# Two reorderings in the attention stage of a fused block: the keys' low halves on VectorE, the landmark products on GpSimd

**Profile.** How to read it: one execution, slowest core, us unless ns; L and a number is a source line. 1 busy time by engine, 2 the same in 40 slices (tenths; PEclk the granted TensorE clock), 3 DMA queues, 4 the chain that set the end, 5 groups by cost and what they waited for, 6 DMA issues and landing times. The chain is left out here.

```text
span 1748.3 us, 34876 instructions
## 1 busy us (share of the span) xinstructions
PE 1627.8 (93%) x11116; PEld 1584.2 (91%) x11116; DVE 1383.3 (79%) x4362; ACT 837.3 (48%) x1680; POOL 427.8 (24%) x534
## 2 busy tenths in 40 slices
PE   1599999999999999998599999999999999999997
PEld 1499999999999999998499999999999999999997
DVE  2588888888888988887678888889888887677673
ACT  1467667766667676666233323333333333333331
POOL 1344444443443444343200101101011010010100
PEclk9999999999999999999799999999999999999999
DMA  4211122221222221201200111101111011010110
GB/s 120 82 58 53 55 68 68 71 68 44 61 68 71 68 62 43 86 26 57 66 29 29 56 40 52 55 28 55 53 33 55 28 55 58 28 55 32 51 37 20
DMA packets 73659, 93.67 MB, mean 54 GB/s; under 512 B 32318, under 2 KB 51712, under 8 KB 73568
## 3 DMA queue, kind: packets, MB, share of 16 engines
q1 hardware_dynamic: 71616, 91.05, 17.1%
q10 hardware_dynamic: 1952, 1.66, 0.4%
HBM read 53.30 MB, written 39.39 MB: 53 GB/s over the span
## 5 line engine op out<-in xcount | busy, mean ns | idle before, releaser
L406 PE MATMUL bank<-w,b_hid 128*128 128x284 f32 x2304 | 324.2, 297 | 0.2 <-DVE b_hid L1714 0.2
L406 PE MATMUL bank<-b_xt,w 128*128 128x384 f32 x1536 | 318.6, 343 | 0.0
L406 PEld LDWEIGHTS bank<-w,b_hid 128*128 128x128 f32 x2304 | 309.0, 189 | 0.6 <-DVE b_hid L1714 0.4
L406 PEld LDWEIGHTS bank<-b_xt,w 128*128 128x128 f32 x1536 | 269.0, 190 | 0.0
L1635 ACT ACTIVATE b_hid<-bank 128x384 fp32r<-128x384 f32 x256 | 126.0, 492 | 260.8 <-PE bank L1570 260.8
L1669 POOL TENSOR_TENSOR b_yy<-b_yl,bz 128x272 f32<-128x272 f32 x32 | 23.2, 725 | 683.0 <-DMA b_yl<-y_spill 683.0
L1714 DVE SCALAR_TENSOR_TENSOR b_hid<-bank,b_hid 128x384 fp32r<-128x384 f32 x256 | 142.1, 555 | 23.4 <-ACT b_hid L1635 22.1
L915 POOL TENSOR_TENSOR a_ks<-a_kw,a_ks 128x400 fp32r<-128x400 f32 x64 | 102.7, 1605 | 166.8 <-ACT a_ks L834 166.8
L662 PE MATMUL bank<-a_ew,a_ek 128*128 128x256 f32 x512 | 118.9, 386 | 15.8 <-ACT a_ek L785 15.8
L1065 DVE TENSOR_SCALAR a_ck<-bank,a_ln 128x384 f32<-128x384 f32 (+1 forms) x128 | 79.0, 622 | 58.5 <-PE bank L732 58.5
L662 PEld LDWEIGHTS bank<-a_ew,a_ek 128*128 128x128 f32 x512 | 96.8, 194 | 29.1 <-ACT a_ek L785 16.5
(11 more groups left out here) (214 smaller groups left out, 3909.0 us busy)
## 6 DMA issues: line engine op xcount, KB each, us to landing
a_x<-in_x SPq DMA_DIRECT2D x64, 256.0 KB, 3.9
h_spill<-a_h SPq DMA_DIRECT2D x32, 384.0 KB, 4.2
pq_spill<-a_pq SPq DMA_DIRECT2D x32, 384.0 KB, 4.1
b_pq<-pq_spill SPq DMA_DIRECT2D x32, 384.0 KB, 3.4
b_h<-h_spill SPq DMA_DIRECT2D x32, 384.0 KB, 3.8
out<-b_out SPq DMA_DIRECT2D x32, 384.0 KB, 2.5
a_h<-in_txt SPq DMA_DIRECT2D x32, 128.0 KB, 2.1
a_pk<-in_w SPq DMA_DIRECT2D x1, 568.0 KB, 3.7
```

The costliest lines, as they stand in the source:

```text
L406: mm = pe.matmul(out, a, b, start=start and n == 0, stop=stop and n == len(passes) - 1)
```

**Old kernel.**

- time, median of 3 runs: 1752.45 us (1750.6 to 1753.89)
- profiled execution, its own time / its span: 1750.11 us / 1748.3 us
- TensorE matmuls busy, 400 to 500 us: 97.92 us of 100
- VectorE busy, 400 to 500 us / 500 to 600 us: 85.56 / 88.00 us of 100
- ScalarE busy, 400 to 500 us: 68.20 us of 100
- GpSimd busy, 400 to 500 us: 44.19 us of 100
- granted TensorE clock, 100 to 800 us: 1.00

**Reference program.**

```python
h = concat([tok_layer(x), txt], axis=1)                # 32 x 384 x 256
query = layernorm(h)
Q, K, V = heads(query @ Wq.T + bq), heads(query @ Wk.T + bk), heads(query @ Wv.T + bv)   # 16 heads of 16
L = K[:, :, landmark_idx, :]
C_Q = max(|Q|^2 + |L|^2 - 2 Q.L, 0)
C_K = max(|K|^2 + |L|^2 - 2 K.L, 0)
W   = exp(-C_K[landmarks] / temperature) + REG * I
Z   = exp(-C_K / temperature)^T @ V
out = exp(-C_Q / temperature) @ solve(W, Z) / norm     # then an output projection and a feed-forward layer
```

**Modification.** The remainder of the keys' square is split in two steps on GpSimd, one for each half of the model's 256 columns, and the landmark products are put between them. On VectorE the two steps that take the keys' low half go ahead of the low half of `x` (`low_x`) and of the statistics of the sample before (`stats_before`); before, they stood behind these.

```diff
-            def low_square(stage):
+            def low_square(stage, *halves):
                 whole, square, used = (KW, KS, "ck") if stage == "ak" else (QW, QS, "cq")
 
                 def step(x):
-                    for i in range(2):
+                    for i in halves:
                         po.wait_ge(square_high[stage].sem, square_high[stage].upto(x, i))
...
-            stages = [(3, affine), (5, system), (4, low_square("ak")), (4, landmarks), (4, low_square("aq"))]
+            stages = [(3, affine), (5, system), (4, low_square("ak", 0)), (4, landmarks), (4, low_square("ak", 1)),
+                      (4, low_square("aq", 0, 1))]
...
             opening = [(2, v_exp_k(0)), (2, v_exp_k(1))]
+            near = [(1, low_x), (2, stats_before, 1), (4, low("ak", 0)), (4, low("ak", 1))]
             if CH == 2:
+                near = near[2:] + near[:2]
...
-                (5, take_turned), (4, low_xt), (2, inverse(0)), (2, inverse(1)), (2, y), (1, low_x), (2, stats_before, 1),
-                (4, low("ak", 0)), (4, low("ak", 1)), rest[0], (4, low("aq", 0)), rest[1], (4, low("aq", 1)),
+                (5, take_turned), (4, low_xt), (2, inverse(0)), (2, inverse(1)), (2, y)] + near + [
+                rest[0], (4, low("aq", 0)), rest[1], (4, low("aq", 1)),
```

**Estimate beforehand.** TensorE was taken to bound the first phase. Removing its landmark wait (recorded 13.8 to 17.4 us; 17 to 23 us over 32 turns), with part perhaps given back, was put at 16.5 us, giving 1736 us, range 1730 to 1747 us.

**Effect.** The edit saved 0.83% of the run time.

The changed kernel took 1738.18 us (median of 4, 1736.06 to 1739.47) against 1753.17 us for the kernel before on the same chip: a ratio of 0.9917, 95% interval 0.9898 to 0.9935, so 15.0 us faster. The forecast was 1736 us.

What follows compares the result with a forecast made beforehand.

Steps and rivals of the forecast that it cites:

- TensorE bounds the phase, and its one regular wait is for the landmark operand: First phase: TensorE busy about 98 of 100 us; weight loads of the key distances idle 0.73 us, matmuls 0.53 us.
- The products would end 0.4 to 2.5 us before TensorE needs them: GpSimd's landmark products end near 507.5 us, or 509.6 us if blocked by low x; TensorE falls idle at 510.0 us.
- So the whole wait goes: TensorE ahead of the key distances: the whole landmark-operand wait vanishes, recorded as 13.8 to 17.4 us.
- Nothing is added: the low half of x and the statistics slip by 1.2 us, and the same work follows: VectorE behind the keys' low half: the two steps come 1.2 us later, with no work added.
- Part would be given back at VectorE's product of exp(k): VectorE's second product ends no earlier, at 516.42 us; TensorE would want it some 0.6 us sooner; part may be lost.
- One sum for both halves of the change: VectorE's and GpSimd's reorderings together: one gain of 16.5 us, giving 1736 us.
- The sum: 16.5 us: Whole kernel: recorded waits 13.8 to 17.4 us, or 17 to 23 us over 32 turns; 16.5 us taken.
- The way to slower: VectorE, 88% busy, becomes the bound: VectorE steps stretched or waiting: half of the turns lose 0.3 us, about 1757 us; chance of slower 0.07.
- The earlier wait for ScalarE's squares: VectorE at the keys' low half: could cost 0.6 us a turn beyond its slack at the query distances.

**Why the prediction was right.**

The main cause is shown: in every steady turn TensorE waited 0.73 us for the landmark operand, that operand waited for the keys' low half, and the low half stood behind two other steps on VectorE. With the keys' low half moved forward on VectorE alone, the kernel took 1743.45 us against 1753.34 us (ratio 0.9940, 0.9920 to 0.9960); with the landmark products moved forward on GpSimd alone it took 1754.9 us (ratio 1.0013, 0.9997 to 1.0029).

- *TensorE bounds the phase, and its one regular wait is for the landmark operand.* Right. The wait was 0.73 us of weight loads in a turn of 23.97 us, and the turn fell to 23.51 us once it was gone.
- *The products would end 0.4 to 2.5 us before TensorE needs them.* Right, at the late end: GpSimd got almost nothing done while VectorE took the low half of x, so that four products took 3.53 us instead of 1.71 us, and they were ready 0.45 us early (503.10 against 503.55 us).
- *So the whole wait goes.* The wait for the landmark operand went; the gain of its whole length did not come, and here the forecast failed. The two key distances write to banks (parts of TensorE's output memory) that hold the query projection, and VectorE frees these when it takes the queries' low half. Now that moment sets the start: 0.10 us are lost ahead of the first distance and 0.23 us ahead of the second. With the queries' low half moved forward too, both gaps vanished, the turn fell by another 0.32 us to 23.19 us, and the kernel took 1732.95 us against 1753.34 us. The forecast looked at the operands of the waiting step but not at who frees its output bank.
- *Nothing is added: the low half of x and the statistics slip by 1.2 us, and the same work follows.* Not quite. They slip by 1.35 us, since VectorE stands idle for 0.16 us between the keys' two low halves until ScalarE's second square is done, and the queries' low halves come 0.21 and 0.23 us later in the turn than before. That makes up the larger part of the new bank wait; some 0.1 us of it (an estimate) had been hidden behind the landmark wait.
- *Part would be given back at VectorE's product of exp(k).* Something was given back, but elsewhere, at the banks. In the changed kernel that product delays no weight load between 130 and 750 us. With the queries' low half moved forward as well it does, 2.2 us over eight turns.
- *One sum for both halves of the change.* The forecast did not separate them. GpSimd's half is worth nothing alone, and on top of VectorE's order it takes 0.13 us off the turn (23.64 to 23.51 us): without it a square remainder on GpSimd is in flight when VectorE starts on the low half of x, that step takes 2.17 instead of 2.03 us, and the query banks are freed later by as much. Over the 28 full turns that is some 4 us, an estimate from the turns; the medians differ by 5 us, but their intervals overlap.
- *The sum: 16.5 us.* Measured: 15.0 us by the medians, 12.1 us of it in 26 steady turns at 0.46 us. The forecast took 0.53 to 0.73 us per turn over 32 turns, 17 to 23 us, and a discount for the product of exp(k). The term that it mis-sized is the gain per turn: 0.73 us less the bank wait of 0.33 us is 0.40 us, and the other 0.06 us are not placed. That the time came within some 2 us of the forecast is partly luck: a discount made for a wait that did not come stood in for one that was not foreseen, and 4 us of the difference of the medians do not show in the profiled executions.
- *The way to slower: VectorE, 88% busy, becomes the bound.* It did not. The earlier wait for ScalarE's squares, which the forecast named here, came to the 0.16 us above. VectorE's idle time ahead of the distances went from 34.0 to 30.2 us between 300 and 700 us, so most of its slack is still there, although its release of the query banks now costs TensorE 0.33 us in each turn.

That such a wait was left could not be seen in the matmul rows. The busy time of the engines from 300 to 700 us (stretch, length, then busy us and instructions of TensorE's matmuls, its weight loads, VectorE, ScalarE and GpSimd, then TensorE's granted clock, DMA share and GB/s), in the kernel before:

```profile
300.00:700.00 400.00, 391.65 (x2603) 377.01 (x2602) 342.05 (x925) 278.88 (x521) 170.39 (x232) 1.00 0.21 61
```

in the changed kernel:

```profile
300.00:700.00 400.00, 400.00 (x2656) 382.94 (x2654) 345.15 (x962) 283.05 (x527) 183.31 (x238) 1.00 0.22 64
```

and with the queries' low half moved as well:

```profile
300.00:700.00 400.00, 400.00 (x2696) 386.93 (x2694) 347.58 (x970) 286.58 (x533) 186.78 (x244) 1.00 0.23 65
```

By their modelled ends the matmuls fill all 400 us in both of the last two, at the full granted clock, yet the last kernel gets 40 more of them done; the weight loads rise from 382.94 to 386.93 us. The Trainium skill, "Perfetto Trace Analysis", section "Identifying the Most-Contended Engine", says that matmul busy time is a poor measure of the room left and names the busy share of weight loads as one of two measures to use instead. The trace agrees.

**What to carry to other kernels.**

When a change takes away the wait that comes last, look at every condition of the waiting step, the release of its output bank included, and find which of them ends next: the gain is the distance to that one, not the whole wait. Work out where that next condition lies after the change, since steps that are moved forward push others back (here by some 0.2 us). Test the two halves of a reordering on two engines one by one; here one half carried about 10 us, and the other was worth nothing without it. On a TensorE that shows no idle time, look for what is left in the gaps of the weight loads and in the time of a turn.

**What the runs showed of the hardware.**

VectorE's subtraction with both inputs in SBUF (64x1024, the low half of x; SBUF is the on-chip memory that holds the operands) and GpSimd's products hold each other up. In the changed kernel a landmark product took 0.47 us in the median and up to 2.29 us beside that subtraction. The other way, started while a GpSimd subtraction was in flight with 0.36 us of its recorded 1.04 us to go, the VectorE subtraction took 2.17 us instead of 2.03 us.

A small VectorE step shows the effect in that direction more strongly. It is an elementwise step on 128x34 with two inputs in SBUF, and it comes while GpSimd takes a remainder of the squares, of 1.0 us. Its shortest, median and longest time (ns) in the kernel before, with GpSimd's order alone, and with the queries' low half moved as well:

```profile
L1102 DVE TENSOR_TENSOR a_zv<-a_bvz,a_z x32: 195/960/973, 127.2 to 842.5; 128x34 f32<-128x34 f32 x32
L1103 DVE TENSOR_TENSOR a_zv<-a_bvz,a_z x32: 184/1001/1014, 126.1 to 843.9; 128x34 f32<-128x34 f32 x32
L1103 DVE TENSOR_TENSOR a_zv<-a_bvz,a_z x32: 195/362/928, 130.2 to 827.4; 128x34 f32<-128x34 f32 x32
```

With no GpSimd step beside it, it took 0.195 us. In the steady turns of all five kernels it ended 0.05 to 0.06 us after the GpSimd step that was running when it started, however much of that was still to go: it does not start later in the profile, it only looks longer.

The Trainium skill, "SBUF — State Buffer", section "SBUF: two separate sides", says that VectorE, in an operation with two SBUF inputs, and a GpSimd operation that reads SBUF take a shared pair of ports as an exclusive lock, and that whichever comes second is blocked for the whole instruction of the first. The stretched product and the stretched small step agree with that. The last part of a GpSimd record seems to hold nothing up any more: the small step ended 0.05 us behind the record though it takes 0.195 us alone, so some 0.14 us of the record's end did not block it (an estimate from these two numbers), and the 0.14 us that the large subtraction lost are 0.22 us less than the recorded overlap of 0.36 us. GpSimd's recorded spans are rough, so no run here tells whether the lock or the record is shorter.

From the end of a VectorE step that frees a bank to the first weight load that waited for it took 0.11 to 0.12 us, at both key distances (503.53 to 503.65 and 504.61 to 504.72 us).
